# Attention probabilities turned by VectorE in 32x32 blocks and placed by DMA, in place of TensorE transposes

## Chip, cores and metric

One core of one Trainium2 chip runs the kernel. The metric is the device time of one execution in microseconds (us); three executions of the kernel before took 708.09, 709.53 and 710.89, median 709.53. The profiled execution took 711.79, 2.26 more than that median; its span from first to last instruction is 710.0, with 1.8 around it.

## What is computed

A Perceiver-like block in float32 with three residual parts: cross attention of 32 sequences of 32 tokens onto 257 context rows each, then a gated retention layer, then a feed-forward layer with ternary weights and 8-bit activations. The change lies in the first part:

```python
Q = split_heads(q @ W_q + b_q)          # 16 heads of 32
K = split_heads(k @ W_k + b_k)          # k = v = ctx: 32 x 257 x 512
V = split_heads(v @ W_v + b_v)
scores = jnp.einsum('bhqd,bhkd->bhqk', Q, K) / math.sqrt(D_K)
scores = jnp.where(mask == 0, jnp.float32(-1000000000.0), scores)
attn = jax.nn.softmax(scores, axis=-1)
out = jnp.einsum('bhqk,bhkd->bhqd', attn, V)
return out.transpose(0, 2, 1, 3).reshape(q.shape[0], -1, D_MODEL) @ W_o + b_o
```

## The kernel before

Every engine has its own program, written out by hand; order on an engine is program order, and semaphores order the engines among each other. A wait at the head of an engine's queue therefore holds everything behind it on that engine. Five engines take part: TensorE (`pe`), VectorE (`dve`), ScalarE (`act`), GpSimd (`pool`) and SyncE (`sp`), which issues most DMAs.

After a start (layer norm, queries), a loop runs over 16 pairs of sequences, p = 0 to 15 (`pair_of_sequences` on each engine). In a pair, keys and values of both sequences come from seven products each (`project_keys`, `project_values`, line 466), a Strassen-like scheme in which each factor is split in a high and a low part; one call is 12 matmuls. The operands of the seven are sums of context parts: GpSimd forms them (`add_to_first` lines 1221 and 1222, `add_three` 1229, `add_all` 1236), ScalarE rounds the high part (`context_part_high`, 910), VectorE forms the low part (`context_part_low`, 1407). VectorE also puts the products together (`sum_two` 1508, `sum_three` 1514, `keys_of` 1522, `values_of` 1530).

For each of the two sequences (`par` 0 and 1) TensorE makes the scores (`score`, 509), VectorE masks them and takes the row minimum (`mask_scores`, 1472), ScalarE exponentiates (952), and VectorE inverts the sums and weighs the last, 257th row (`weigh_last`, 1479 and 1481). The probabilities then lie with queries on partitions; to be mixed with the values they must have keys on partitions. For that TensorE turns them in eight 128x128 transposes through the identity (`turn`, 522), ScalarE copies the result to `pT` (`keep_turned`, 960), TensorE mixes (`mix`, 537, 64 small matmuls), VectorE adds the last row and scales (`keep_mixed`, 1490 and 1494), TensorE turns the mixed rows (`turn_mixed`, 547), and VectorE stores them with the bias into `QO` (`keep_output`, 1501). Sequence 0 of a pair is turned at the end of the pair, sequence 1 in the next pair; both are mixed in the next pair, between its key products:

```
key 0, key 1 | mix 0, turn 1 | key 2, key 3 | turn_mixed 0, mix 1 | key 4, 5, 6 | value 0 | score 0 ...
```

SyncE's loop does three things in a pair: wait until the previous context is split and load the next (`load_context`, 320, two DMAs of 512 KB), then load the last value rows of each sequence (`load_last`, 325) as their buffers come free. GpSimd also loads the feed-forward weights through its own DMA queue in chunks of 1 MB (`load_chunk`, 1266): two chunks in each of pairs 1 to 4 and one in each of pairs 6 to 11; ScalarE sums or rounds and stores them after the pair's `keep_keys` (942), and the next chunk waits for that. GpSimd clips the rounded chunks in pairs 5 to 12 (1290).

After the loop come the output projection in eight token tiles (`project_output`), the residual sums, and then the other two layers. GpSimd adds a bias row to the residual in four steps (1324), which the residual sums wait for.

Of the kernel before, what the change touches and what calls it, by code (L numbers as in the profile page):

```python
# [30 lines left out]
P = 128  # L31
# [21 lines left out]
def build_block(nc, x, ctx_t, last_t, mask, ident, decay,  # L53
                w_xq, w_xk, w_xv, w_xo, w_q, w_k, w_v, w_g, w_o, w_1, w_2,
                b_xq, b_xk, b_xv, b_xo, b_g, b_o, gamma, beta, b_1, b_2, last_values, out):
    with ExitStack() as stack:
# [58 lines left out]
        raw = [sb(f"raw{i}", [C, WHOLE], F32, (143 + 4 * i) * K) for i in range(2)]  # L115
# [5 lines left out]
        pT = sb("pT", [2, C, P], F32, at + 16448)  # L121
        first_two, first_three = sb("first_two", [2, HALF], F32, at + 20544), sb("first_three", [2, HALF], F32, at + 22592)
# [9 lines left out]
        o_sb, klast = sb("o_sb", [C, DH], F32, at + 10336), sb("klast", [C, B], F32, at + 10848)  # L132
        last_part = [sb("last_part0", [C, DH], F32, 151 * K + 27712), sb("last_part1", [C, DH], F32, at + 11360)]
        assert at + 11872 <= END
# [4 lines left out]
        vlast = sb("vlast", [D], F32, 79 * K)  # L139
        key_sum = [sb(f"key_sum{i}", [2, HALF], F32, at + 2048 * i) for i in range(3)]  # L140
        value_sum = [sb(f"value_sum{i}", [2, HALF], F32, (151 * K + 16448 + 2048 * i, 81 * K)[i // 2]) for i in range(3)]
# [56 lines left out]
        probs_turned, probs_kept = sem("probs_turned"), sem("probs_kept")  # L198
# [99 lines left out]
        def _(sp):  # L298
# [29 lines left out]

            sp.wait_ge(weights_low, 1)
# [7 lines left out]
            with sp.Fori(1, PAIRS) as p:  # L337
# [12 lines left out]
            load_weight(4)  # L350
            sp.wait_ge(values_projected, PARTS * PAIRS)
# [43 lines left out]
        def _(pe):  # L395
# [97 lines left out]
            def score_inputs(p, par):  # L493

                pe.wait_ge(queries_picked, 4 * p + 2 * par + 2)
                if par == 0:
                    pe.wait_ge(keys_kept, p + 1)
                    pe.wait_ge(keys_summed, 5 * p + 5)
                    if later(p):
                        pe.wait_ge(probs_kept, 4 * p)  # L500
                else:
                    pe.wait_ge(scores_masked, 8 * p + 4)
# [10 lines left out]
            def turn(p, par):  # L513

                pe.wait_ge(exps_ready, 8 * p + 4 * par + 4)
                if par == 0:
                    pe.wait_ge(scores_masked, 8 * p + 8)
                else:
                    pe.wait_ge(probs_kept, 4 * p + 2)
                for half in range(2):  # L520
                    for g in range(C):
                        last = pe.transpose(bank[4 + half][:, g * P:(g + 1) * P],  # L522
                                            probs[par][:, g, half * P:(half + 1) * P], idf[:, :])
                    last.then_inc(probs_turned, 1)

            def mix(p, par):

                pe.wait_ge(probs_kept, 4 * p + 2 * par + 2)
                pe.wait_ge(values_kept, p + 1)
                pe.wait_ge(values_summed, 5 * p + 5)  # L530
                if par or later(p):
                    pe.wait_ge(mixed_kept, 2 * p + par)
                for g in range(C):
                    for half in range(2):
                        for j in range(HG):
                            h = HG * g + (j - g) % HG
                            last = pe.matmul(bank[6][DH * j:DH * (j + 1), 3 * P + g * DH:3 * P + (g + 1) * DH],  # L537
                                             pT[:, half, g, j * S:(j + 1) * S], vals[par][:, half, h * DH:(h + 1) * DH],
                                             start=(half == 0), stop=(half == 1))
                last.then_inc(mixed, 1)  # L540

            def turn_mixed(p, par):

                pe.wait_ge(mixed_kept, 2 * p + par + 1)
                if par or later(p):
                    pe.wait_ge(OT_kept, 2 * p + par)
                pe.transpose(bank[7][:, 3 * P:4 * P], o_sb[:, :, :].rearrange("p g w -> p (g w)"), idf[:, :]).then_inc(mixed_turned, 1)

            def pair_of_sequences(p):

                project_keys(p, 0)
                project_keys(p, 1)
                if later(p):
                    mix(p - 1, 0)
                    turn(p - 1, 1)
                project_keys(p, 2)
                project_keys(p, 3)
                if later(p):
                    turn_mixed(p - 1, 0)
# [8 lines left out]
                project_values(p, 2)  # L568
                project_values(p, 3)
                score_inputs(p, 1)  # L570
                if later(p):
                    turn_mixed(p - 1, 1)
# [29 lines left out]
            project_output(1)  # L602
            mix(PAIRS - 1, 0)
            turn(PAIRS - 1, 1)
            project_output(2)
            turn_mixed(PAIRS - 1, 0)
            mix(PAIRS - 1, 1)
            project_output(3)
            turn_mixed(PAIRS - 1, 1)
# [239 lines left out]
        def _(act):  # L849
# [105 lines left out]
            def keep_turned(p, par):  # L955
                for half in range(2):
                    act.wait_ge(probs_turned, 4 * p + 2 * par + half + 1)
                    if half == 0 and (par or later(p)):
                        act.wait_ge(mixed, 2 * p + par)
                    act.activation(pT[:, half, :, :], bank[4 + half][:, :].rearrange("p (g n) -> p g n", g=C), ACT.Copy).then_inc(probs_kept, 1)  # L960

# [21 lines left out]
            def pair_of_sequences(p, between=None, more=True):  # L983
# [3 lines left out]
                if later(p):  # L987
                    keep_turned(p - 1, 1)
# [16 lines left out]
                if more:  # L1005
                    context_part_high(p + 1, 2)
                    context_part_high(p + 1, 3)
                    keep_turned(p, 0)
# [38 lines left out]
            keep_turned(PAIRS - 1, 0)  # L1047
            output_high(2)
            split_weight(4)
            keep_turned(PAIRS - 1, 1)  # L1050
# [132 lines left out]
        def _(pool):  # L1183
# [107 lines left out]

            pool.wait_ge(q_kept, 2 * C)
# [6 lines left out]
            for p in range(PAIRS):  # L1299
# [21 lines left out]
            for k in range(T // 2):  # L1321
                pool.wait_ge(x_landed[k], 32)
# [51 lines left out]
        def _(dve):  # L1374
# [91 lines left out]
            def mask_scores(p, par):  # L1466

                if later(p):
                    hold(dve, 5, last_weighed, 2 * p - 1 + par)
# [14 lines left out]
            def keep_mixed(p, par):  # L1484
# [3 lines left out]
                if par or later(p):  # L1488
                    dve.wait_ge(mixed_turned, b)
                dve.tensor_tensor(o_sb[:, :, :], last_part[par][:, :, :],  # L1490
                                  bank[6][:, 3 * P:4 * P].rearrange("p (g w) -> p g w", g=C), ALU.add).then_inc(mixed_summed, 1)
                dve.wait_ge(sums_inverted, b + 1)
                dve.wait_ge(mixed_summed, b + 1)
                dve.tensor_tensor(o_sb[:, :, :], o_sb[:, :, :], rrow[:, par, :].unsqueeze(2).broadcast_to([P, C, DH]),
                                  ALU.mult).then_inc(mixed_kept, 1)

            def keep_output(p, par):

                b = 2 * p + par
                dve.wait_ge(mixed_turned, b + 1)  # L1500
                dve.tensor_tensor(QO[:, :, bass.ds(b * S, S)], bank[7][:, 3 * P:4 * P].rearrange("p (j q) -> p j q", j=HG),
                                  bxv[:, :].unsqueeze(2).broadcast_to([P, HG, S]), ALU.add).then_inc(OT_kept, 1)
# [31 lines left out]
            def pair_of_sequences(p, more=True):  # L1534
# [6 lines left out]
                if later(p):  # L1541
                    keep_mixed(p - 1, 0)
# [4 lines left out]
                if later(p):  # L1547
                    keep_output(p - 1, 0)
                    keep_mixed(p - 1, 1)
# [3 lines left out]
                mask_scores(p, 0)  # L1553
                if more:
# [7 lines left out]
                if later(p):  # L1562
                    keep_output(p - 1, 1)
# [56 lines left out]
            output_low(1)  # L1620
            output_low(2)
            add_output(0)
            add_output(1)
            keep_mixed(PAIRS - 1, 0)
            split_weight(4)
            keep_output(PAIRS - 1, 0)
            add_output(2)
            keep_mixed(PAIRS - 1, 1)
            measure_tokens(0)
            add_output(3)  # L1630
            keep_output(PAIRS - 1, 1)
# [245 lines left out]
def layout(inputs):  # L1877
# [5 lines left out]
    def by_place(a):  # L1883

        heads = a.reshape(C, HG, DH, -1)
        return np.stack([np.stack([heads[g, (p - g) % HG] for g in range(C)]) for p in range(HG)]).reshape(D, -1)
# [29 lines left out]
```

## Time and profile before

| what | value |
|---|---|
| time, median of three runs | 709.53 us |
| profiled execution, its time / its span | 711.79 / 710.0 us |
| TensorE matmuls busy | 688.2 us, 97% of the span |
| VectorE / ScalarE / GpSimd busy | 513.3 / 367.1 / 221.6 us |
| chain of work that ended last | 90% TensorE, 6% VectorE, 2% ScalarE |
| one pair of sequences in the loop | 25.5 us, sixteen of them |

Matmuls are pipelined, so a busy TensorE is not one at its peak. The chain of work is followed back from the last instruction to what released it at each step; an engine that is on it for long stretches without a break sets the time there. The timeline lists instructions of one engine with their start, their duration and, in brackets, the idle time before them and what ended it.

### The profile page before, as it was taken

What the parts mean: (1) busy time and instruction counts of PE and PEld (TensorE: products, weight loads), DVE (VectorE), ACT (ScalarE), POOL (GpSimd) and SP (SyncE); (2) the same over time, 40 slices, a digit from 0 to 9 for tenths busy, and PEclk for the clock granted to TensorE, in tenths of its full rate; (3) what the DMA queues carried; (4) which work ended last, traced back from release to release, by engine and by line L of the source; (5) the groups of instructions that cost most, each with busy time, mean ns of one, the idle gap of its engine ahead of it and who ended that gap; (6) DMA issues with size and microseconds to landing.
All of it is one profiled execution on the core that took longest, in us unless ns stands there. A gap on an engine that the chain in (4) does not pass through costs nothing.

```text
span 710.0 us, 20238 instructions
## 1 busy us (share of the span) xinstructions
PE 688.2 (97%) x7844; PEld 588.9 (83%) x7844; DVE 513.3 (72%) x1319; ACT 367.1 (52%) x725; POOL 221.6 (31%) x289
## 2 busy tenths in 40 slices
PE   7999999999999999999999999799999999999987
PEld 7789999999999999999999999688766767766743
DVE  6677576676777767668667676758479798898786
ACT  3464667657466666665765544534324423442434
POOL 1742223313324414323332231602142233324120
PEclk9989999999999999999999999999999999999999
DMA  7404325415212321430410122655001102102101
GB/s 252 130 9 174 99 94 184 131 57 181 61 43 91 122 66 63 122 107 23 126 59 21 53 60 83 248 171 187 1 1 38 35 19 52 45 7 52 45 1 45
DMA packets 50450, 59.63 MB, mean 84 GB/s; under 512 B 17872, under 2 KB 38608, under 8 KB 49136
## 3 DMA queue, kind: packets, MB, share of 16 engines
q1 hardware_dynamic: 46416, 42.28, 19.5%
q0 software_dynamic: 3328, 16.78, 6.9%
q8 instruction: 19, 0.31, 0.2%
q10 hardware_dynamic: 672, 0.13, 0.1%
q14 instruction: 15, 0.12, 0.1%
HBM read 53.22 MB, written 2.16 MB: 78 GB/s over the span
## 4 chain that ended last, share of the span: by engine, by line
PE 90%; DVE 6%; ACT 2%; issue 1%; DMA 0%; POOL 0%; DVEq 0%; ACTq 0%
PE bank L466 46%; PE bank L247 21%; PE bank L522 4%; PE bank L710 3%; PE bank L537 3%; PE bank L509 3%; PE bank L749 3%; PE bank L670 1%; PE bank L657 1%; PE bank L424 1%; PE bank L645 1%; DVE s_sb L1697 1%; DVE h_max L1704 1%; DVE h_sb L1681 1%; PE bank L431 1%
## 5 line engine op out<-in xcount | busy, mean ns | idle before, releaser
L466 PE MATMUL bank<-seen_high,keyw_high 128*128 128x256 f32 x448 | 130.6, 292 | 0.0
L466 PE MATMUL bank<-valw_high,seen_high 128*128 128x256 f32 x448 | 130.0, 290 | 0.0
L466 PE MATMUL bank<-valw_high,seen_low 128*128 128x256 f32 x448 | 126.8, 283 | 0.0
L466 PE MATMUL bank<-valw_low,seen_high 128*128 128x256 f32 x448 | 126.7, 283 | 0.0
L466 PE MATMUL bank<-seen_low,keyw_high 128*128 128x256 f32 x448 | 126.6, 283 | 0.0
L466 PE MATMUL bank<-seen_high,keyw_low 128*128 128x256 f32 x448 | 126.6, 283 | 0.0
L466 PEld LDWEIGHTS bank<-valw_high,seen_high 128*128 128x128 f32 x448 | 85.7, 191 | 13.2 <-issue 13.2
L466 PEld LDWEIGHTS bank<-seen_high,keyw_high 128*128 128x128 f32 x448 | 85.5, 191 | 0.7
L466 PEld LDWEIGHTS bank<-valw_low,seen_high 128*128 128x128 f32 x448 | 85.8, 192 | 0.0
L466 PEld LDWEIGHTS bank<-seen_low,keyw_high 128*128 128x128 f32 x448 | 85.7, 191 | 0.0
L466 PEld LDWEIGHTS bank<-valw_high,seen_low 128*128 128x128 f32 x448 | 85.7, 191 | 0.0
L466 PEld LDWEIGHTS bank<-seen_high,keyw_low 128*128 128x128 f32 x448 | 85.6, 191 | 0.0
L1407 DVE TENSOR_TENSOR seen_low<-raw,seen_high 128x512 fp32r<-128x512 f32 x96 | 75.8, 789 | 0.2
L910 ACT ACTIVATE seen_high<-raw 128x512 fp32r<-128x512 f32 x96 | 59.6, 628 | 31.1 <-POOL raw L1229 25.1
L952 ACT ACTIVATE probs<-probs,nmax 128x257 f32<-128x257 f32 x128 | 63.5, 499 | 22.6 <-DVE nmax L1472 22.5
L1508 DVE TENSOR_TENSOR first_two<-bank,first_two 128x512 f32<-128x512 f32 x32 | 22.1, 692 | 63.1 <-PE bank L466 63.1
L1236 POOL TENSOR_TENSOR raw<-raw 128x512 f32<-128x512 f32 x16 | 20.7, 1293 | 123.3 <-DVE seen_low L1407 123.3
L960 ACT ACTIVATE pT<-bank 128x512 f32<-128x512 f32 x64 | 34.7, 595 | 38.8 <-PE bank L522 38.7
L1522 DVE SCALAR_TENSOR_TENSOR kT<-bank,bxk,first_two 128x256 f32<-128x256 f32 x64 | 28.1, 481 | 32.9 <-PE bank L466 32.9
L1472 DVE CUSTOM_DVE_ANT_0 probs<-bank,mbias 128x257 f32<-128x257 f32 x128 | 47.5, 421 | 0.0
L942 ACT ACTIVATE kT<-bank,bxk 128x256 f32<-128x256 f32 x32 | 13.5, 472 | 53.4 <-PE bank L466 53.4
L1221 POOL TENSOR_TENSOR both<-raw 128x512 f32<-128x512 f32 x16 | 20.7, 1294 | 51.0 <-DMA raw<-in_ctx_t 51.0
(246 smaller groups left out, 1581.0 us busy)
## 6 DMA issues: line engine op xcount, KB each, us to landing
raw<-in_ctx_t SPq DMA_DIRECT2D x32, 512.0 KB, 4.9
stage<-in_w POOLq DMA_DIRECT2D x16, 1024.0 KB, 6.0
X<-in_x SPq DMA_DIRECT2D x8, 512.0 KB, 4.4
v_last<-last_values SPq DMA_DIRECT2D x32, 64.0 KB
out<-X SPq DMA_DIRECT2D x8, 256.0 KB, 2.3
stage<-in_w_xv SPq DMA_DIRECT2D x1, 1024.0 KB, 7.9
stage<-in_w_xq SPq DMA_DIRECT2D x1, 1024.0 KB, 10.8
stage<-in_w_xk SPq DMA_DIRECT2D x1, 1024.0 KB, 7.1
```

The lines of the kernel that those rows point to most:

```text
L247: last = pe.matmul(to, left(i, c), right(j, c), start=(c == 0 and i + j == 0), stop=(c == C - 1 and i == 1))
L466: last = pe.matmul(to[:, m * HALF:(m + 1) * HALF], left[i][:, c, m * P:(m + 1) * P], right[j][:, c, :], start=(fresh and m == 0 and c == 0 ...
L509: last = pe.matmul(bank[4 + g][S * place:S * (place + 1), 0:KEYS], qs[par][rows, g, :], kT[par][rows, g, :], start=True, stop=True)
L522: last = pe.transpose(bank[4 + half][:, g * P:(g + 1) * P], probs[par][:, g, half * P:(half + 1) * P], idf[:, :])
L537: last = pe.matmul(bank[6][DH * j:DH * (j + 1), 3 * P + g * DH:3 * P + (g + 1) * DH], pT[:, half, g, j * S:(j + 1) * S], vals[par][:, half ...
L910: act.activation(seen[j][0][:, :, :], context_parts()[j], ACT.Copy).then_inc(context_high, 1)
L952: act.activation(probs[par][:, g, :], probs[par][:, g, :], ACT.Exp, bias=nmax[:, par, g:g + 1], scale=-1.0, accum_out=rowsum[:, par, g:g + ...
L960: act.activation(pT[:, half, :, :], bank[4 + half][:, :].rearrange("p (g n) -> p g n", g=C), ACT.Copy).then_inc(probs_kept, 1)
L1407: dve.tensor_tensor(low[:, :, :], context_parts()[j], high[:, :, :].bitcast(F32), ALU.subtract).then_inc(context_split, 1)
L1472: dve.tensor_tensor_reduce(out=probs[par][:, g, :], in0=bank[4 + g][:, 0:KEYS], in1=mbias[:, :], scale=-SCALE, scalar=BIG, op0=ALU.add, op ...
L1508: dve.tensor_tensor(first_two[:, :, :], whole[place], first_two[:, :, :], ALU.subtract).then_inc(summed, 1)
L1522: last = dve.scalar_tensor_tensor(out=kT[par][:, g, 0:WHOLE], in0=left[:, m, :], scalar=bxk[:, g:g + 1], in1=right[:, m, :], op0=ALU.add, ...
```

## The change

The eight transposes of the probabilities leave TensorE. VectorE turns them in one instruction per sequence, in independent 32x32 blocks, into a tile `blocks` (there is one, for both sequences). SyncE then puts the blocks in place: four DMAs of 128 KB write them from 32 partitions each into a DRAM tensor `moved` in runs of 512 B, and after these have landed one DMA of 512 KB reads that into `pT`, of which there are now two. ScalarE's copies `keep_turned` fall away. Both sequences are mixed one behind the other, after value product 0 of the next pair, into two banks; TensorE's scores of the next pair wait for VectorE's sums of both. The mixed rows are turned by VectorE in 32x32 blocks as well (an order of the rows of the output weights, prepared on the host, makes up for the rest), and GpSimd adds their bias (`bias_mixed`) in place of VectorE's `keep_output`. The rest of the diff moves tiles to other addresses.

SyncE:

```diff
+            def move_blocks(p, par):
+                sp.wait_ge(probs_turned, 2 * p + par + 1)
+                for j in range(HG):
+                    sp.dma_start(moved[par].rearrange("(r k) (h j n) -> j k h r n", r=HG, j=HG, n=P)[j],
+                                 blocks[S * j:S * (j + 1), :, :, :].rearrange("k (h r) g q -> k h r (g q)", r=HG)
+                                 ).then_inc(blocks_out, 16)
+                sp.wait_ge(blocks_out, 16 * HG * (2 * p + par + 1))
+                sp.dma_start(pT[par][:, :, :, :, :].rearrange("p h j g q -> p (h j g q)"), moved[par]).then_inc(blocks_in[par], 16)
...
+            def pair_of_sequences(p):
                 sp.wait_ge(context_split, PARTS * p)
                 load_context(p)
-                for par in range(2):
-                    sp.wait_ge(last_weighed, 2 * p - 1 + par)
-                    load_last(2 * p + par, par)
+                sp.wait_ge(last_weighed, 2 * p - 1)
+                load_last(2 * p, 0)
+                move_blocks(p - 1, 0)
+                sp.wait_ge(last_weighed, 2 * p)
+                load_last(2 * p + 1, 1)
+                move_blocks(p - 1, 1)
...
             load_weight(4)
+            move_blocks(PAIRS - 1, 0)
+            move_blocks(PAIRS - 1, 1)
             sp.wait_ge(values_projected, PARTS * PAIRS)
             for w, n in ((w_v, "v"), (w_g, "g")):
```

TensorE (`score_inputs` of sequence 0 waits for `mixed_summed`, 2 * p, in place of `probs_kept`):

```diff
             def mix(p, par):
-                pe.wait_ge(probs_kept, 4 * p + 2 * par + 2)
+                pe.wait_ge(blocks_in[par], 16 * (p + 1))
...
                 project_keys(p, 0)
                 project_keys(p, 1)
-                if later(p):
-                    mix(p - 1, 0)
-                    turn(p - 1, 1)
                 project_keys(p, 2)
                 project_keys(p, 3)
-                if later(p):
-                    turn_mixed(p - 1, 0)
-                    mix(p - 1, 1)
                 project_keys(p, 4)
                 project_keys(p, 5)
                 project_keys(p, 6)
                 project_values(p, 0)
+                if later(p):
+                    mix(p - 1, 0)
+                    mix(p - 1, 1)
                 score_inputs(p, 0)
...
-                turn(p, 0)
```

GpSimd:

```diff
+            def bias_mixed(p):
+                for par in range(2):
+                    b = 2 * p + par
+                    pool.wait_ge(mixed_turned, b + 1)
+                    pool.tensor_tensor(QO[:, :, b * S:(b + 1) * S], o_turned[:, :, :], bxv[:, :].unsqueeze(2).broadcast_to([P, C, S]), ALU.add).then_inc(OT_kept, 1)
...
                 if p + 1 < PAIRS:
                     add_to_first(p + 1)
+                if p:
+                    bias_mixed(p - 1)
...
             for k in range(T // 2):
+                if k == 2:
+                    bias_mixed(PAIRS - 1)
                 pool.wait_ge(x_landed[k], 32)
```

VectorE:

```diff
+            def turn_probs(p, par):
                 b = 2 * p + par
+                if par or later(p):
+                    dve.wait_ge(blocks_out, 16 * HG * b)
+                dve.wait_ge(exps_ready, 4 * b + 4)
+                dve.transpose(blocks[:, :, :, :].rearrange("p k g q -> p (k g q)"),
+                              probs[par][:, :, 0:WHOLE].rearrange("p g (k w) -> p k g w", w=S)).then_inc(probs_turned, 1)
+            def turn_mixed(p, par):
+                b = 2 * p + par
+                dve.wait_ge(mixed_kept, b + 1)
+                if par or later(p):
+                    dve.wait_ge(OT_kept, b)
+                dve.transpose(o_turned[:, :, :], o_sb[par][:, :, :]).then_inc(mixed_turned, 1)
...
                 context_part_low(p, 4)
                 if later(p):
-                    keep_mixed(p - 1, 0)
+                    turn_probs(p - 1, 1)
                 sum_three(p, keys_projected, keys_summed)
...
                 keys_of(p, 7, 0, 1, whole[3], two, ALU.subtract)
+                if later(p):
+                    for par in range(2):
+                        keep_mixed(p - 1, par)
+                    for par in range(2):
+                        scale_mixed(p - 1, par)
+                    turn_mixed(p - 1, 0)
                 sum_two(p, values_projected, values_first, values_summed, 0)
                 mask_scores(p, 0)
+                if later(p):
+                    turn_mixed(p - 1, 1)
                 if more:
                     context_part_low(p + 1, 0)
...
                 values_of(p, 6, 1, 0, whole[2], two, ALU.add)
+                turn_probs(p, 0)
                 weigh_last(p, 1)
```

After the loop TensorE makes output tiles 0 to 3, then both mixes of the last pair; ScalarE's split of the query weights waits until the last blocks have left their tile, and the loads of the weights `v` and `g` stand behind the last `move_blocks` on SyncE's queue.

## Rows read from the trace of the kernel before

**Rows 1.** The page, part 1: busy us (share), instructions.
```profile
PE 688.2 (97%) x7844; PEld 588.9 (83%) x7844; DVE 513.3 (72%) x1319; ACT 367.1 (52%) x725; POOL 221.6 (31%) x289
```

**Rows 2.** The chain over one pair: start us, us, what.
```profile
403.24 0.87 PE bank L522 x8
...
406.98 0.69 PE bank L537 x50
407.68 1.02 PE bank L522 x8
...
411.58 0.11 PE bank L547
...
428.75 0.87 PE bank L522 x8
```

**Rows 3.** One line's instructions on VectorE: duration ns min/median/max.
```profile
L1605 DVE TENSOR_TENSOR oT_low<-QO,oT_high x4: 1219/1225/1226, 459.2 to 478.6; 128x1024 fp32r<-128x1024 f32 x4
L1494 DVE TENSOR_TENSOR o_sb<-o_sb,rrow x32: 291/293/1292, 77.0 to 474.1; 128x128 f32<-128x128 f32 x32
L1672 DVE TENSOR_SCALAR y_sb<-y_sb,y_quant x8: 486/486/1585, 525.2 to 690.1; 128x512 f32<-128x512 f32 x8
```

**Rows 4.** Timeline of GpSimd in the same pair.
```profile
408.54 1.29 POOL L1236 TENSOR_TENSOR raw<-raw 128x512 f32<-128x512 f32 x1 [10.08 <-DVE seen_low L1407]
409.78 0.36 POOL L1244 COPY qs<-QO 128x128 f32<-128x128 f32 x1
...
419.22 1.28 POOL L1221 TENSOR_TENSOR both<-raw 128x512 f32<-128x512 f32 x1 [8.59 <-DMA raw<-in_ctx_t]
420.46 1.29 POOL L1222 TENSOR_TENSOR raw<-raw,raw 128x512 f32<-128x512 f32 x1
```

**Rows 5.** Timeline of VectorE in the same pair.
```profile
407.72 0.68 DVE L1407 TENSOR_TENSOR seen_low<-raw,seen_high 128x512 fp32r<-128x512 f32 x1
...
421.84 0.69 DVE L1407 TENSOR_TENSOR seen_low<-raw,seen_high 128x512 fp32r<-128x512 f32 x1
...
423.53 0.69 DVE L1530 TENSOR_TENSOR vals<-first_three,bank 128x512 f32<-128x512 f32 x1 [0.40 <-PE bank L466]
424.13 0.17 DVE L1479 RECIPROCAL rrow<-rowsum 128x4 f32<-128x4 f32 x1
...
425.82 0.29 DVE L1501 TENSOR_TENSOR QO<-bank,bxv 128x128 f32 x1
426.03 0.68 DVE L1407 TENSOR_TENSOR seen_low<-raw,seen_high 128x512 fp32r<-128x512 f32 x1
```

**Rows 6.** Timeline of SyncE's queue: start us, us, what.
```profile
413.36 0.97 SPq L320 DMA_DIRECT2D raw<-in_ctx_t  x2
...
442.41 1.92 SPq L306 DMA_DIRECT2D X<-in_x  x4
```

**Rows 7.** DMA issues: count, KB each, median us from issue to landing.
```profile
raw<-in_ctx_t SPq DMA_DIRECT2D x32, 512.0 KB, 4.9
stage<-in_w POOLq DMA_DIRECT2D x16, 1024.0 KB, 6.0
...
out<-X SPq DMA_DIRECT2D x8, 256.0 KB, 2.3
...
last_values<-vlast SPq DMA_DIRECT2D x1, 64.0 KB, 2.5
```

**Rows 8.** Timeline of GpSimd, a weight chunk in pair 11.
```profile
340.56 0.80 POOL L1266 DMA_DIRECT2D stage<-in_w  x1 [6.44 <-ACT w2q L981]
```

**Rows 9.** Windows of one pair: busy us (count), PEclk, DMA share, GB/s.
```profile
71.50:97.00 25.50, 25.50 (x381) 24.00 (x379) 17.41 (x56) 16.65 (x37) 7.00 (x10) 1.00 0.39 131
...
403.08:428.62 25.54, 25.54 (x381) 24.04 (x380) 17.33 (x56) 12.83 (x32) 5.92 (x8) 1.00 0.16 47
```

**Rows 10.** The chain after the loop: start us, us, what.
```profile
452.98 2.30 DVE last_part L1481
```

**Rows 11.** Timeline of GpSimd after the loop.
```profile
450.91 6.61 POOL L1324 TENSOR_TENSOR X<-X,row_xo 128x1024 f32<-128x1024 f32 x2 [0.16 <-DMA X<-in_x]
```

More of the change, by code:

```diff
@@ L114, in build_block @@
         seen = [operand(f"seen{j}", (83 + 4 * j if j < 4 else 131 + 4 * (j - 4)) * K) for j in range(7)]
-        raw = [sb(f"raw{i}", [C, WHOLE], F32, (143 + 4 * i) * K) for i in range(2)]
+        raw = [sb(f"raw{i}", [C, WHOLE], F32, (111 + 36 * i) * K) for i in range(2)]
+        blocks = sb("blocks", [WHOLE // S, C, S], F32, 143 * K)
+        first_two, first_three = sb("first_two", [2, HALF], F32, 79 * K), sb("first_three", [2, HALF], F32, 81 * K)
         QO = sb("QO", [C, B * S], F32, U + 64 * K)
@@ L511, in score @@
                     last.then_inc(scores_ready, 1)
[L513 to L524, printed above, removed]
             def mix(p, par):
-                pe.wait_ge(probs_kept, 4 * p + 2 * par + 2)
+                pe.wait_ge(blocks_in[par], 16 * (p + 1))
                 pe.wait_ge(values_kept, p + 1)
                 pe.wait_ge(values_summed, 5 * p + 5)
-                if par or later(p):
-                    pe.wait_ge(mixed_kept, 2 * p + par)
+                pe.wait_ge(scores_masked, 8 * p + 8)
                 for g in range(C):
@@ L536, in mix @@
                             h = HG * g + (j - g) % HG
[L537 to L538 removed]
+                            last = pe.matmul(bank[6 + par][DH * j:DH * (j + 1), 3 * P + g * DH:3 * P + (g + 1) * DH],
+                                             pT[par][:, half, j, g, :], vals[par][:, half, h * DH:(h + 1) * DH],
                                              start=(half == 0), stop=(half == 1))
                 last.then_inc(mixed, 1)
[L542 to L547, printed above, removed]
             def pair_of_sequences(p):
@@ L568, in pair_of_sequences @@
                 project_values(p, 2)
+                score_inputs(p, 1)
                 project_values(p, 3)
-                score_inputs(p, 1)
-                if later(p):
-                    turn_mixed(p - 1, 1)
                 score(1)
@@ L602, in _ @@
             project_output(1)
+            project_output(2)
+            project_output(3)
             mix(PAIRS - 1, 0)
-            turn(PAIRS - 1, 1)
-            project_output(2)
-            turn_mixed(PAIRS - 1, 0)
             mix(PAIRS - 1, 1)
-            project_output(3)
-            turn_mixed(PAIRS - 1, 1)
             project_output(4)
@@ L953, in exponentiate @@
                                    accum_out=rowsum[:, par, g:g + 1]).then_inc(exps_ready, 1)
[L955 to L960, printed above, removed]
             flat = [t[:, :, :].rearrange("p c n -> p (c n)") for t in stage]
@@ L1620, in _ @@
             output_low(1)
+            turn_probs(PAIRS - 1, 1)
             output_low(2)
@@ L1623, in _ @@
             add_output(1)
-            keep_mixed(PAIRS - 1, 0)
             split_weight(4)
-            keep_output(PAIRS - 1, 0)
             add_output(2)
-            keep_mixed(PAIRS - 1, 1)
+            for par in range(2):
+                keep_mixed(PAIRS - 1, par)
+            for par in range(2):
+                scale_mixed(PAIRS - 1, par)
+            turn_mixed(PAIRS - 1, 0)
             measure_tokens(0)
+            turn_mixed(PAIRS - 1, 1)
             add_output(3)
-            keep_output(PAIRS - 1, 1)
             output_low(3)
@@ L1910 @@
             for n, a in arrays.items()}
+    moved = [nc.dram_tensor(f"moved{i}", (P, WHOLE * C), F32, kind="Internal").ap() for i in range(2)]
     last_values = nc.dram_tensor("last_values", (B, HG, C * DH), F32, kind="Internal").ap()
     out = nc.dram_tensor("out", (B * S, D), F32, kind="ExternalOutput").ap()
-    build_block(nc, last_values=last_values, out=out, **args)
+    build_block(nc, last_values=last_values, moved=moved, out=out, **args)
     r = run_bass_kernel_spmd(nc, [{f"in_{n}": a for n, a in arrays.items()}], core_ids=[0])
```

56 lines of the change are left out of this document (25 added, 31 removed).

## The prediction, made before the changed kernel was run

> **What bounds the kernel now.** I read three views. The page's first part has TensorE's matmuls busy for 97% of the span and VectorE for 72% [rows 1]. A modelled busy share proves little, so the chain of waits came next: over a whole pair it never leaves TensorE, and from one `turn` to the next it takes 25.51 us (403.24 to 428.75) [rows 2]. The loop is bound by TensorE's work alone; what other engines do is hidden. The timelines of the others, read last, show how much slack they have, and that is what the change spends.
>
> **What leaves TensorE.** In a pair the chain holds two turns of the probabilities (0.87 and 1.02) and two of the mixed rows (0.11 each) [rows 2]: 2.11 us. A pair could shrink to 25.51 - 2.11 = 23.4. One new wait is certain: `score_inputs` stands right behind the second mix and waits until VectorE has summed it. That is a VectorE instruction of 128x128, 0.29 [rows 3], and two hops between engines. A hop costs 0.14: GpSimd starts at 408.54 [rows 4] after a VectorE low part that ended at 407.72 + 0.68 = 408.40 [rows 5]. So 0.6 comes back, and TensorE's own floor is 24.0. Over 15 pairs that is a gain of about 22, if nothing else becomes the bound. ScalarE's copies and VectorE's `keep_output` fall away; both were hidden behind TensorE and give nothing. VectorE's scaling of the sums and its turn of sequence 0's mixed rows (0.29 each) come behind them and lie beside value product 1.
>
> **What the probabilities do instead.** A path that was short (turn, copy, mix) becomes long, and it closes on itself. I add one round, from `turn_probs` of sequence 0 to the same instruction a pair later.
>
> - VectorE's turn of 128x1024: no row has one. A two-input instruction of that size takes 1.22 [rows 3]. Lower bound 0.97, twice the 0.486 of a one-input instruction on 512 elements [rows 3]; upper bound 2.4, if blocks go at half the rate of the 1.22. I take 1.2, the row of the same size.
> - The write: four DMAs are issued 0.48 apart, as four loads in 1.92 [rows 6]. A store of 64 KB from 32 partitions landed in 2.5, one of 256 KB in 2.3 [rows 7]. Last issue plus landing: 3 x 0.48 + 2.5 = 3.94. Bounds 3.74 (with 2.3) and 4.9, the landing of 512 KB in runs of 1 KB [rows 7].
> - `turn_probs` of sequence 1 must wait for that write, because there is one tile `blocks`: 1.2, and its own write 3.94.
> - SyncE is in order, so the next context load stands behind both writes. It issues the read of 512 KB (0.48), then the context. Alone the context takes 5.86 from first issue (413.36) [rows 6] to GpSimd's first addition (419.22) [rows 4]. The read just ahead on the same queue pushes it; between 0 and 3 us (half of a 1 MB load's 6.0 [rows 7]) I take 1.0, since its issue already covers part. Together 7.34.
> - GpSimd adds twice and then adds the bias of sequence 0: 1.24 + 1.29 + 0.36, the last priced by a copy of the same size [rows 4]: 2.89. This order matters. VectorE's `turn_mixed` of sequence 1 waits for that bias, so VectorE now stands still until the next context has landed, with low parts, value sums and masks queued behind it, and the products of TensorE that wait for those.
> - VectorE then turns (0.29, as above), makes low part 0 and two sums (421.84 to 424.13 less 0.40 of waiting, 1.89), the inverse and the masks of sequence 1 (424.13 to 425.82, 1.69), low part 1 and a value sum (0.6 each) [rows 5]: 5.1. Then `turn_probs` of the next pair.
> - Five hops of 0.14: 0.7.
>
> Sum: 1.2 + 3.94 + 1.2 + 3.94 + 7.34 + 2.89 + 5.1 + 0.7 = 26.3. That is 0.8 above the present 25.5 and 2.3 above TensorE's floor, so the ring and not TensorE would set the pair: 15 rounds, +12. With the low bounds of turn, write and push it is 26.3 - 0.46 - 0.4 - 1.0 = 24.4; with the high ones of turn and write 26.3 + 2.4 + 1.9 = 30.6.
>
> **What the late context collides with.** Weight chunks are issued 13.0 us after their pair's start (340.56 in pair 11, which began three pairs of 25.51 ahead of 404.11, where the turn of 403.24 ends) [rows 2, 8], 3.7 after the context (413.36 - 404.11 = 9.25) [rows 6]. Today the two just miss each other. The chunk hangs on ScalarE behind key product 4, and that comes 0.69 + 1.02 + 0.11 + 0.69 = 2.5 sooner when mixes and turns leave the gap before it [rows 2]: 10.5. The context moves to 1.2 + 3.94 + 1.2 + 3.94 + 0.48 and some hops, 11.3, counted from the pair's start. They now run together. A chunk keeps all 16 DMA engines for (0.39 - 0.16) x 25.5 / 2 = 2.9 us [rows 9], the bound from above; from below nothing. I take half, 1.5, with 14 chunks in the loop (two in pairs 1 to 4, one in 6 to 11): +21.
>
> The Trainium skill has a rule for this ("DMA: Bandwidth & Descriptors", Queues, rings and completion order): an engine takes turns between its queues packet by packet. By it every context packet waits its turn until the chunk is through, a delay of the whole 2.9 and a sum of +41 in place of +21; no run here shows it yet. It is the second rival.
>
> **A port.** `turn_probs` of sequence 1 follows the same low part as GpSimd's `add_all`. An instruction there took 1.29 instead of 0.29 when that addition ran (408.54) [rows 3, 4], so up to 1.0 a round, +15. I count nothing, for the turn now starts later, when most of the addition is over, and keep the 15 for the range.
>
> The skill ("SBUF — State Buffer", Who interferes with whom) says that a VectorE instruction with one input, outside its two-port modes, does not meet GpSimd at all; by it the sum is as I have it, by the row 15 more. The rows have one case with one input, 0.486 stretched to 1.585 [rows 3], at a rate that would be the two-port one.
>
> **The end.** VectorE's `last_part` lies on the chain with 2.30 [rows 10] while GpSimd adds rows for 6.61 [rows 11]; the last two row additions now come after the last pair's bias, so some 2.0 is won there. But these additions, the token norm behind them on GpSimd's queue and the loads of `v` and `g` behind the last moves all come later, as does ScalarE's split of the query weights, which waits for the last write: half of the 6.61 and a little more, 4 (bounds 0 and 8). Net +2.
>
> **Sum.** 12 + 21 + 2 = +35 on the profiled execution's 711.8, 746.8. That execution was 2.3 above the median of the runs shown, so I predict 744.
>
> **The rivals.**
> - *The ring is quick and TensorE stays the bound* (faster). It decides when a round with all its DMA delays comes to less than 25.5, so push and chunk may cost no more than a few tenths. At the low bound of 24.4: 15 x 1.1 = 16 won, 711.8 - 16 + 2 - 2.3 = 695. For it: stores land in 2.3 [rows 7] and DMA is busy only 16 to 39% [rows 9]. Against it: two writes, a read and a context load stand one behind the other in each round. Chance 0.22. A round that comes out at 25.5 by accident gives no change: 0.08.
> - *Chunks cost the context their whole time.* 711.8 + 12 + 41 + 2 - 2.3 = 764. For it: both now start within a microsecond. Against it: the chunk depends on the pair's pace and may drift away. 0.19.
> - *VectorE turns at half rate.* Two turns of 2.4 in each round, 15 x 2.4 = 36: 780. For it: nothing in the trace has this operation. Against it: VectorE's rows of one element per step agree at 1.2. 0.13.
>
> That the turns stay on TensorE is excluded by the code.
>
> **How the numbers follow.** My forecast has 0.38: 744. The two dearer cases add 0.32 of slower. A change under 0.5% (3.5 us) is about what a measurement of this kernel cannot tell from none. So faster 0.22, same 0.08, slower 0.70. The range from 694 to 776 takes in the quick ring (695), the full chunks (764) and a half-rate turn that is partly hidden, and leaves out the half-rate turn at its full price.
>
> **What the changed profile would show.** If I am right, 288 matmuls fewer; VectorE turns of about 1.2; each pair 26.3 in pairs 12 to 14, about 27.8 in 6 to 11 and 29.3 in 1 to 4; TensorE idle for over 2 us a pair, most of it before a mix; the chain running through DMA, GpSimd's context additions and VectorE, with `turn_mixed` released by GpSimd; the write landed about 4 us after the turn. I am wrong if the chain still lies on TensorE throughout a pair, if the blocks land within 6 us of the second turn, or if pairs with and without chunks are equally long.

## The result, and the profile after

The changed kernel takes 790.49 us (median, 790.08 to 793.65) against 710.21 of the kernel before beside it: a ratio of 1.1124, with an interval from 1.1094 to 1.1154, so 80 us slower. The forecast was slower too, but 744. The profiled spans are 787.9 and 710.0, 77.9 apart. From the first to the last of VectorE's inversions of the sums that belong to sequence 1 (one in each pair) it takes 458.8 in place of 387.1, 71.7 more; the end behind the last of them takes 258.2 in place of 252.2, 6.0 more. The loss lies in the loop.

The page, part 1, for [rows 1]:

```profile
PE 686.6 (87%) x7541; PEld 580.0 (74%) x7556; DVE 531.8 (67%) x1351; ACT 334.8 (42%) x661; POOL 237.4 (30%) x321
```

TensorE lost 288 instructions by its weight loads (7844 to 7556), as many as there were transposes, and 10% of the span: it waits now. VectorE's turns (one line's instructions, duration in ns min/median/max) and the page's DMA issues (count, KB, us to landing), for [rows 7]:

```profile
L1502 DVE STREAM_TRANSPOSE blocks<-probs x32: 1227/1240/1248, 69.7 to 535.8; 128x1024 f32<-128x1024 f32 x32
```

```profile
raw<-in_ctx_t SPq DMA_DIRECT2D x32, 512.0 KB, 7.0
...
moved<-blocks SPq DMA_DIRECT2D x128, 128.0 KB, 2.6
pT<-moved SPq DMA_DIRECT2D x32, 512.0 KB, 3.4
```

The turn costs what the forecast took, 1.2. The context, 4.9 before, now takes 7.0 to land.

A **round** is the time from `turn_probs` of sequence 0 to the same instruction a pair later. Windows of four rounds that start in pairs 2, 6, 11 and 13 (us from the span's start, length, busy time of the engines, PEclk, DMA share, GB/s), for [rows 9]:

```profile
134.33:165.93 31.60, 25.54 (x354) 23.18 (x353) 18.40 (x60) 14.31 (x33) 8.44 (x12) 0.89 0.54 170
257.72:288.66 30.94, 26.13 (x362) 23.98 (x361) 19.22 (x59) 14.26 (x31) 9.98 (x15) 0.89 0.44 140
412.88:442.55 29.67, 26.94 (x378) 25.13 (x376) 19.71 (x60) 14.32 (x32) 9.45 (x14) 0.94 0.39 111
470.52:498.41 27.89, 25.39 (x373) 23.41 (x371) 18.42 (x60) 10.44 (x29) 6.93 (x10) 1.00 0.40 118
```

They stand for the four kinds there are. Four rounds with two weight chunks take 31.9 on average, six with one chunk and GpSimd's clips 31.0, two with clips alone 29.5, two with neither 27.9. Before, nearly every pair took 25.5.

What a round consists of is read from the chain of waits. It has two forms. This is the round of 27.97 that starts in pair 12 (442.55), from the second write's landing on:

```profile
454.24 0.35 SPq L341
...
455.15 0.41 SPq L324
455.76 6.57 DMA raw<-in_ctx_t
...
462.40 1.29 POOL both L1206
463.69 1.25 POOL raw L1207
464.94 0.37 POOL QO L1282
...
465.41 0.32 DVE o_turned L1511
...
466.52 1.30 POOL raw L1214
...
468.54 0.91 ACT probs L948 x4
...
470.52 1.24 DVE blocks L1502
```

This is the ring that was forecast: read issue, context, GpSimd's sums and bias, the turn of the mixed rows. From there (465.41 to 470.52) it runs over GpSimd's next sum and the exponentials, while VectorE is busy without a gap. And this is the round that starts in pair 5 (226.77):

```profile
226.77 1.24 DVE blocks L1502
228.02 0.60 SPq L337
...
229.99 2.44 DMA moved<-blocks
...
232.54 1.26 DVE blocks L1502
...
235.75 2.78 DMA moved<-blocks
...
238.54 5.61 DMA pT<-moved
...
244.20 1.13 PE bank L549 x64
...
245.40 0.30 DVE o_sb L1486
...
245.75 2.93 PE bank L491 x12
248.67 1.09 PE bank L535 x32
249.76 3.59 PE bank L491 x24
...
257.72 1.25 DVE blocks L1502
```

Here the context is not on the chain. The read of sequence 1 takes 5.61; the mix waits for it, TensorE's next product (with the scores behind it) for the mix's sum, and from there the chain stays on TensorE, over products and scores in its order, up to the value sum of VectorE that stands ahead of the next turn. That is a second ring, and the forecast had no sum for it: 5.77 to the second turn, 6.00 to the read, 5.66 for it, 1.20 and 0.35 for mix and sum, 11.97 to the next turn, 30.95 in all. In other rounds that close through the read (pair 10, for one) its last part leaves TensorE for VectorE's masks of sequence 1. Of the 14 rounds from pair 0 to pair 13, eight close through the read (pairs 0, 1 and 5 to 10) and six through the context (2, 3, 4, 11, 12, 13).

What makes that read long is the weight chunk beside it. The DMA issues (KB, us to landing) in two windows, 237.0 to 239.6 in the round above and 454.0 to 455.3 in the quiet round of pair 12:

```profile
stage<-in_w POOLq DMA_DIRECT2D x1, 1024.0 KB, 5.7
pT<-moved SPq DMA_DIRECT2D x1, 512.0 KB, 5.6
...
pT<-moved SPq DMA_DIRECT2D x1, 512.0 KB, 3.5
```

The context is issued right behind the read in both. In the four rounds without a chunk (4, 11, 12, 13) the read of sequence 1 landed in 3.3 to 3.5, in the ten with chunks in 5.6 to 6.5; all eight rounds that close through it have a chunk.

So two theories stood against each other. **A**: the context, late behind both trips on SyncE's queue, sets the loop, as forecast. **B**: the trip of the probabilities itself does, through the read of sequence 1.

### The profile page after: what moved, and what is told of

It is laid out like the page before. It is cut to its first block, busy times and chain, and to the rows that moved or that the text cites. A ratio compares the mean times of both kernels' runs of the same rounds, so it can differ in the third digit from the quotient of the medians.

```text
span 787.9 us, 19775 instructions
## 1 busy us (share of the span) xinstructions
PE 686.6 (87%) x7541; PEld 580.0 (74%) x7556; DVE 531.8 (67%) x1351; ACT 334.8 (42%) x661; POOL 237.4 (30%) x321
## 4 chain that ended last, share of the span: by engine, by line
PE 41%; DMA 23%; DVE 15%; SPq 8%; issue 7%; POOL 3%; ACT 2%; DVEq 1%; ACTq 0%
PE bank L251 18%; PE bank L491 10%; DMA moved<-blocks 10%; SPq L337 7%; DMA pT<-moved 7%; DMA raw<-in_ctx_t 6%; DVE blocks L1502 5%; PE bank L706 3%; PE bank L745 2%; DVE seen_low L1403 2%; PE bank L549 1%; PE bank L535 1%; POOL both L1206 1%; POOL raw L1207 1%; PE bank L666 1%
## 5 line engine op out<-in xcount | busy, mean ns | idle before, releaser
L491 PE MATMUL bank<-valw_high,seen_high 128*128 128x256 f32 x448 | 141.2, 315 | 7.2 <-DVE o_sb L1486 6.8
L491 PE MATMUL bank<-valw_low,seen_high 128*128 128x256 f32 x448 | 133.8, 299 | 0.0
L491 PE MATMUL bank<-valw_high,seen_low 128*128 128x256 f32 x448 | 133.4, 298 | 0.0
L491 PEld LDWEIGHTS bank<-valw_high,seen_high 128*128 128x128 f32 x448 | 92.7, 207 | 27.3 <-issue 15.9
L491 PEld LDWEIGHTS bank<-valw_low,seen_high 128*128 128x128 f32 x448 | 93.3, 208 | 0.0
L491 PEld LDWEIGHTS bank<-valw_high,seen_low 128*128 128x128 f32 x448 | 93.0, 208 | 0.0
L549 PE MATMUL bank<-vals,pT 128*32 128x32 f32 x2048 | 27.1, 211 | 49.8 <-DMA pT<-moved 49.8
L1486 DVE TENSOR_TENSOR o_sb<-last_part,bank 128x128 f32<-128x128 f32 x32 | 9.2, 287 | 80.1 <-PE bank L549 60.4
L549 PEld LDWEIGHTS bank<-vals,pT 128*32 128x32 f32 x2048 | 23.4, 122 | 53.9 <-DMA pT<-moved 51.5
L1502 DVE STREAM_TRANSPOSE blocks<-probs 128x1024 f32<-128x1024 f32 x32 | 39.6, 1238 | 18.2 <-DMA moved<-blocks 18.2
```

Of the source, the lines that this page charges most:

```text
L491: last = pe.matmul(to[:, m * HALF:(m + 1) * HALF], left[i][:, c, m * P:(m + 1) * P], right[j][:, c, :], start=(fresh and m == 0 and c == 0 ...
L549: last = pe.matmul(bank[6 + par][DH * j:DH * (j + 1), 3 * P + g * DH:3 * P + (g + 1) * DH], pT[par][:, half, j, g, :], vals[par][:, half, ...
L1502: dve.transpose(blocks[:, :, :, :].rearrange("p k g q -> p (k g q)"), probs[par][:, :, 0:WHOLE].rearrange("p g (k w) -> p k g w", w=S)).th ...
```

## The experiments

Unless another base is named, each edit is made to the changed kernel (790.5). The kernel before, run beside them, took 710.9 to 711.8.

**The context ahead of the second read.**

```diff
                 load_last(2 * p + 1, 1)
-                move_blocks(p - 1, 1)
+                write_blocks(p - 1, 1)
+                if more:
+                    sp.wait_ge(context_split, PARTS * (p + 1))
+                    load_context(p + 1)
+                read_blocks(p - 1, 1)
```

> SyncE issues the next context load behind the four writes of sequence 1, before it waits for their landing. Theory A (the round closes through the context load, which stands behind both trips on SyncE's queue): the context is issued 4.0 us after the second turn in place of 5.85 + 0.91 = 6.8, so each of 14 rounds falls by 2.8, a quiet one from 27.9 to 25.1; about 750 us. Theory B (the round closes through the trip of sequence 1 itself: turn, write, read, mix, scores): its read now meets a context already in flight and lands later, so nothing is won; 785 to 800 us, with the mix waiting longer for the read.

Measured: 819.3, 29 slower. The chain over the round that starts in pair 10 of this run:

```profile
408.31 1.26 DVE blocks L1515
...
414.82 7.91 DMA pT<-moved
...
422.77 1.12 PE bank L562 x64
...
435.34 1.24 DVE blocks L1515
```

The context was issued 2.0 earlier (4.67 behind the second turn in place of 6.66 in the same round of the changed kernel), and the read beside it took 7.91 in place of 6.30; the round took 32.80 in place of 30.52. All 14 rounds now close through the read, and without a chunk beside it (pairs 11 to 13) it takes 5.2 to 5.5 in place of 3.4 to 3.5. Theory A alone falls: helping the ring that was forecast makes the kernel worse, because the other takes over.

**Own tiles.** The sequences turn into the tiles `pT` that their reads fill later.

```diff
-        blocks = sb("blocks", [WHOLE // S, C, S], F32, 143 * K)
+        blocks = [sb(f"blocks{i}", [WHOLE // S, C, S], F32, at + 16448 + 4096 * i) for i in range(2)]
...
-                if par or later(p):
-                    dve.wait_ge(blocks_out, 16 * HG * b)
```

> Each sequence turns into the tile that its read fills later, so the second turn no longer waits for the first write. VectorE idles about 1.1 us before the second turn in a round. Theory A and theory B alike: each of 15 rounds falls by 1.1, about 774 us. If the single tile is what makes the chain serial altogether (the prediction added the whole write of 3.94 to the round for it), up to 4 us a round: 735 us.

Measured: 791.8, no gain, where both theories had 774. SyncE's queue in this run (start, us, what):

```profile
414.23 2.58 SPq L337 DMA_DIRECT2D moved<-blocks  x4
418.76 0.35 SPq L344 DMA_DIRECT2D pT<-moved  x1
419.32 0.64 SPq L329 DMA_DIRECT2D v_last<-last_values  x1
420.08 2.57 SPq L337 DMA_DIRECT2D moved<-blocks  x4
```

The second turn now starts at 417.80 and has ended by 419.04, but SyncE issues its write only at 420.08: it waits for the first write, issues the read, and then a load of 0.64 that in the changed kernel was hidden beside the turn. Taking the single tile away does not part the trips: the queue's order alone is enough to keep them serial.

**Sequence 1 turned at once.** On top of own tiles, both turns stand at the end of the pair, and SyncE issues both writes, then both reads.

```diff
                 load_last(2 * p, 0)
-                move_blocks(p - 1, 0)
+                write_blocks(p - 1, 0)
                 sp.wait_ge(last_weighed, 2 * p)
                 load_last(2 * p + 1, 1)
-                move_blocks(p - 1, 1)
+                write_blocks(p - 1, 1)
+                read_blocks(p - 1, 0)
+                read_blocks(p - 1, 1)
```

> Own tiles as in the second run, and sequence 1 is turned at the end of its own pair, right behind sequence 0; SyncE issues both writes, then both reads, then the context. Theory A: the context is issued about 10.2 us after the first turn in place of 12.5, so rounds fall by 2.3: about 755 us. Theory B: the read of sequence 1 is issued about 9.7 us after the first turn in place of 11.7 and TensorE's wait for it (3.1 us a pair) goes: rounds with a mix on the chain fall by 2 or more, about 755 us too; which of them it was is seen in the chain, by the context or the read on it.

Measured: 749.5, 41 less. Both rings lost the second trip. The two quiet rounds now take 25.3 and 25.2; that of pair 12 closes through the context, that of pair 13 through the read. In the first, which starts at 409.51, the context's first issue stands at 419.75, 10.2 behind, as expected.

**The other half of the change: the probabilities back on TensorE.**

```diff
             def mix(p, par):
-                pe.wait_ge(blocks_in[par], 16 * (p + 1))
+                pe.wait_ge(probs_kept, 4 * p + 2 * par + 2)
...
                 project_keys(p, 1)
+                if later(p):
+                    turn(p - 1, 1)
...
                 project_values(p, 6)
+                turn(p, 0)
```

> Undoes the half of the change that moves the probabilities: TensorE turns them again and ScalarE copies them, no write, no read; both mixtures together, the mixed rows turned by VectorE and biased by GpSimd stay. If the whole loss lies in the trip through DRAM (theory B), TensorE is the bound again: 25.51 - 0.22 + 0.6 = 25.9 a pair, and some 4 us of the end: 714 to 720 us. If the other half costs too, by VectorE's wait for GpSimd's bias behind a late context (part of theory A), more than 730 us.

ScalarE's copies come back with the turns. Measured: 738.6, against 711.4 beside it. Without the trip the kernel is 52 faster; the other half, the mixtures together and the mixed rows on VectorE, costs 27 where it stands alone. A pair takes 26.8 here. Timelines of VectorE and of GpSimd in this run:

```profile
383.77 2.58 DVE L1506 TENSOR_TENSOR o_sb<-o_sb,rrow 128x128 f32<-128x128 f32 x2
```

```profile
383.62 1.28 POOL L1219 TENSOR_TENSOR both<-raw 128x512 f32<-128x512 f32 x1 [7.10 <-DMA raw<-in_ctx_t]
384.87 1.33 POOL L1220 TENSOR_TENSOR raw<-raw,raw 128x512 f32<-128x512 f32 x1
```

Two scalings of 0.29 [rows 3] take 2.58 while GpSimd adds the context, and they stand ahead of masks that TensorE waits for. In the changed kernel, where the context lands later, the same 32 scalings took 0.28 each (282 to 286 ns): that part of the 27 is not in its 80.

```diff
-                    for par in range(2):
-                        scale_mixed(p - 1, par)
-                    turn_mixed(p - 1, 0)
                 sum_two(p, values_projected, values_first, values_summed, 0)
                 mask_scores(p, 0)
                 if later(p):
-                    turn_mixed(p - 1, 1)
+                    for par in range(2):
+                        scale_mixed(p - 1, par)
+                    for par in range(2):
+                        turn_mixed(p - 1, par)
```

> The run with the probabilities on TensorE (738.6), with VectorE's scaling of the mixed sums and its turn of sequence 0 behind the masks of sequence 0, and the end as in the run on the end. There the two scalings took 1.36 us each in place of 0.29, beside GpSimd's two context sums, ahead of masks that TensorE waits for; a pair took 26.8. If that stretch is the loss in the loop: 1.0 to 1.3 less a pair and 6 in the end, 713 to 717 us. If the loss is the wait for the two sums ahead of the scores, or the mixtures standing together: 728 or more.

Measured: 723.9, between the two expectations. The scalings take 0.286 (median) again, most pairs 25.93 in place of 26.8, and the end behind the last inversion 254.8 in place of 259.8. So 14.6 of the 27 are stretched scalings and the end. Of the rest, 0.4 a pair is the wait of the scores for the two sums, as expected (25.51 - 0.22 + 0.6 = 25.9; in the pair from 384.89 on, TensorE's gap behind the mixes is 0.47); the remaining 6 lie in the end (254.8 against 252.2) and in single pairs (28.1 where the kernel before has 26.3), and what holds those was not tried.

**The end alone.** The last pair's bias behind all four row additions of GpSimd.

```diff
             for k in range(T // 2):
-                if k == 2:
-                    bias_mixed(PAIRS - 1)
...
+            bias_mixed(PAIRS - 1)
```

> The changed kernel with the last pair's bias behind all four row additions on GpSimd. The end took 6.6 us more than before (prediction: 2). If the late additions, and the weight load that waits for them, are the cause: 790.5 - 6 = 784. If the moves on SyncE's queue or ScalarE's wait for the last write are: 788 to 791.

Measured: 784.6, as expected. In the changed kernel the chain there reads:

```profile
549.22 0.40 POOL QO L1282
549.62 5.65 POOL X L1320 x2
...
555.28 5.67 DMA stage<-in_w_k
```

A weight load stood behind those additions on SyncE's queue; in the kernel before it was issued at 457.54, here at 555.28, 97.7 later though the loop ended only 71.9 later.

**Bias, chunks, clips**, each alone: the bias of sequence 0 ahead of GpSimd's context sums; `load_chunk` and `pass_chunk` behind `add_three`; all of `clip_chunk` ahead of `add_to_first`.

```diff
                 if p:
+                    bias_mixed(p - 1, (0,))
+                if p + 1 < PAIRS:
                     add_to_first(p + 1)
```

> GpSimd adds the bias of sequence 0 before the sums of the next context, that of sequence 1 behind them. Theory A: bias 0, a hop and the turn of the mixed rows leave the stretch behind the context's landing: 1.1 us a round in 14 rounds, about 774 us. Theory B: nothing in the rounds that close through the mix (8 or 10 of them): about 783 us. If GpSimd then waits for a late mix before it can add the context, slower than 790.

> The changed kernel with the weight chunks issued behind GpSimd's sums of the next context. If they cost the rounds 1.5 to 2 us each by running beside context and read, as the rounds with and without them say, their 14 give 25 us back: about 765 us. If they now run beside the writes of sequence 0 and 1 instead, little changes: 780 to 790.

> The changed kernel with all four of GpSimd's clips ahead of its sums of the next context, where it waits for that context. In the rounds with clips the stretch from the turn of the mixed rows to the next turn takes 6.4 us in place of 5.1, as two VectorE instructions there take 1.1 beside a clip. If these eight rounds close through that stretch, 8 x 1.3 come back: 780 us. If they close through the read, the mix and the scores, which the clips do not touch: 787 to 791.

Measured: 780.0, 773.0 and 786.1. Each gives part of what the single ring of theory A asks for. The clips show why: the round that starts in pair 11 (clips, no chunk, closed through the context) fell from 29.7 to 27.2, while those of pairs 5 to 10, closed through the read, fell only from 31.0 to 30.9 on average. The late chunks set the read free (3.3 to 3.5 in all 14 rounds), and those six rounds fell to 29.2. They gave 17.5 of the 25 that the rounds with and without them differ by: in the rounds of pairs 2 to 4 they met the writes, whose two landings together take 7.2 to 8.0 on the chain there in place of about 5.1.

**Together**, to see which bound comes next: the late chunks on top of sequence 1 turned at once, then the bias and the clips as well.

> The third run (749.5) with the late chunks. There the ten rounds with chunks take 28.5 on average, quiet ones 25.2 to 26.5. If the chunks' collision with the context is the difference: 749.5 - 10 x 2.4 = 726. If the chunks then meet the writes: 740 or more.

> Own tiles and turn at once, chunks late, GpSimd's clips before its sums of the context, bias of sequence 0 first. Each shortens the stretch from the context's landing to the next turn; if these stretches add up on one ring, rounds fall below TensorE's floor of 24.0 and TensorE sets them: 70 + 15 x 24.5 + 259 + 2 = 699 us, faster than the kernel before. If the trip (turn, write, read, mix, scores) closes first at 25 or more: 706 to 720.

Measured: 727.8 and 719.9. With all four, rounds take about 25.2, and the chain runs through turn, eight writes, read (4.78 in the round at 379.94), mix and scores: theory B's ring, at its shorter length. A last run adds the end and one more order on SyncE's queue.

```diff
                 write_blocks(p - 1, 0)
-                sp.wait_ge(last_weighed, 2 * p)
-                load_last(2 * p + 1, 1)
                 write_blocks(p - 1, 1)
                 read_blocks(p - 1, 0)
                 read_blocks(p - 1, 1)
+                sp.wait_ge(last_weighed, 2 * p)
+                load_last(2 * p + 1, 1)
```

> The run with all four (719.9), with two more edits: the last pair's bias stands behind all four row additions on GpSimd in the end, and SyncE loads the last value rows of sequence 1 behind the reads in place of between the two writes. There the end is 6.8 us longer than before the change (from the last inverse of the sums to the last instruction) and the round closes through turn, eight writes, read, mix and scores at 25.2, with 0.7 of it in that load. If so: 6 from the end and 0.5 x 14 from the loop, 707 us, within 1% of the kernel before. If the round stays because reads and context share the DMA engines: 714.

Measured: 707.4 against 711.6, a ratio of 0.9947 (0.9922 to 0.9973): level with the kernel before to within 1%, and 83 less than the change as it was made. The window of one pair in this run, and the chain over one:

```profile
321.94:346.55 24.61, 23.91 (x362) 22.20 (x362) 19.37 (x59) 14.46 (x31) 10.83 (x15) 1.00 0.64 183
```

```profile
324.71 8.89 PE bank L500 x72
333.60 1.42 PE bank L558 x90
...
335.10 0.30 DVE o_sb L1494
...
335.44 1.70 PE bank L500 x12
```

TensorE is the bound again in this pair, 24.6 against a forecast floor of 24.0; the rest is short waits for VectorE, whose turns stand ahead of a value sum and a low part.

## Why the prediction was wrong

- **The direction was right, and so was its reason.** The floor of TensorE fell (24.0 forecast; 24.6 reached once both rings were shorter), a chain through DMA took its place, and VectorE's `turn_mixed` waited for GpSimd behind the context. The wait of 0.6 for the two sums was right too: with the probabilities left on TensorE, pairs came to 25.93 (25.9 by it).
- **The step that failed is "I add one round".** I followed one ring, through the context, and gave the read of sequence 1 only its issue and a push of 1.0 on the context. I did not ask who waits for that read: mix, sum, products and scores, the next turn. This second ring measured 30.95 in pair 5, where the sum had 27.8 (26.3 and a chunk). The chunk's delay I put on the context alone; the read took it too (5.6 to 6.5 in place of 3.3 to 3.5), and so the second ring was the one that closed eight rounds. I had named "TensorE idle for over 2 us a pair, most of it before a mix" as a sign of being right, without asking what that wait does to the round.
- **The ring that was forecast was undersized by 1.6.** In the round of 27.89: turn and write 5.77 and 5.78, forecast 5.14 each; the four writes are issued 0.65 apart and not 0.48. Read issue to GpSimd's first addition 8.24, forecast 7.34. Additions, bias and hop 2.99, and VectorE 5.11, as forecast. Of 71.7 in the loop, 14 rounds at 27.93 in place of 25.5 are 34, where the sum had 12; the rest goes with chunks and clips.
- **The single tile** was given the whole second write (3.94 and a turn). SyncE's order kept the two trips serial without it: own tiles alone brought nothing, own tiles with another order on SyncE and both turns at the end of the pair 41. The other order with a single tile was not run.
- **Chunks**: +21 forecast, 17.5 came back when they were moved. The size was about right, the place was not: most of it goes through the read. By the rule of the Trainium skill that was the second rival ("DMA: Bandwidth & Descriptors", Queues, rings and completion order) it would have been 41; the 17.5 does not bear that out, nor do the 3.4 that two chunks added to the context's landing (10.7 in place of 7.3 in the rounds of pairs 2 and 3), against 5.8 for two at 2.9. On the read one chunk did add 2.2 to 3.1, near the 2.9, but the rounds did not grow by as much, since the ring through the context was the longer one without it.
- **Clips** had no term. The rounds of pairs 4 and 11, with clips and no chunk, took 1.6 more than the two quiet ones; in that of pair 11 two VectorE instructions took 1.10 (beside GpSimd's third context sum, which a clip pushes back) and 1.13 (beside the other clips), in the quiet round of pair 12 0.27 and 0.68. In the six rounds with clips and a chunk, 3.1 above the quiet ones, the clips alone gave 0.2 back and the chunks alone 1.8: where two rings are this close, costs do not add up.
- **The port**: I looked for it at the turn alone, and rightly counted nothing there (1227 to 1248 ns in all 32; with own tiles 1.24, though `add_all` runs beside it for 1.0 of that). Instructions with two inputs I gave nothing either: the scalings took 0.28 in the changed kernel, but 1.36 each (median) with the turns on TensorE, and two more paid in the rounds with clips. The Trainium skill's "SBUF — State Buffer" (Who interferes with whom) tells the two apart: with one input, outside the two-port modes, there is no contention. On the turns the trace agrees with it.
- **The end**: +2 forecast, +6.0 measured. The late additions were seen, the load of the key weights behind them on SyncE's queue was not.

The rival of turns at half rate was excluded by 1.24. In the changed kernel TensorE was never the bound of a whole pair, so the fast rival needed edits that were not in the change.

## What to carry to other kernels

When work moves from the bounding engine to a chain of transfers, write down every consumer of each transfer and close every loop of waits, not only the longest that comes to mind; here eight rounds closed through one ring and six through another, and easing one fed the other. Ask, too, which transfers are in flight beside each one: a chunk on another queue made a read of 3.4 us one of 6. A queue that issues in order is a resource of its own: the order of eight writes, two reads and one load on SyncE, with a second buffer and an earlier turn, was worth 41 us, the second buffer alone none. An instruction that costs 0.3 us when it stands alone is priced by what runs beside it where it will stand.

## What was not expected of the hardware

TensorE's clock falls where it waits for the read. Windows of 4 us in the round that starts at 226.77 (busy time of the engines, PEclk, DMA share, GB/s):

```profile
236.00:240.00 4.00, 4.00 (x77) 3.87 (x78) 2.10 (x5) 3.18 (x3) 0.62 (x1) 1.00 0.75 205
240.00:244.00 4.00, 0.35 (x39) 0.24 (x28) 0.29 (x1) 0.30 (x1) 0.00 (x0) 1.00 0.97 367
244.00:248.00 4.00, 3.34 (x74) 3.21 (x75) 0.91 (x4) 0.63 (x1) 0.80 (x1) 0.51 0.57 198
```

After 4 us with 0.35 of work it ran at 0.51, the lower of its two levels, 1.2 GHz, just when the chain came back to it: a product of 12 matmuls and the scores took 2.93 and 1.09 there, against 1.69 and 0.65 on the chain of the run with all four edits, at full clock. These two alone are 1.7 us of that round. Here the stall is paid twice: the wait, and slower work right behind it.
